# Relative attention: TensorE's loop border moved behind the values, ScalarE's q and k work spread over odd steps, copies of probabilities walked by head

**Profile.** One profiled execution on the slowest core, in us unless ns is written; L12 is line 12 of the kernel. 1 busy time (PEld: TensorE's weight loads), 2 busy tenths in 40 slices (PEclk: granted clock), 3 DMA queues, 4 the chain that ended last, 5 costly groups with the idle time before them and its releaser, 6 DMA issues. The chain is left out here.

```text
span 4533.2 us, 121903 instructions
## 1 busy us (share of the span) xinstructions
PE 4071.7 (90%) x40028; PEld 2818.2 (62%) x40028; DVE 3002.3 (66%) x10724; ACT 2557.7 (56%) x6589; POOL 1290.8 (28%) x1690
## 2 busy tenths in 40 slices
PE   4888886989998789999999998888999999999887
PEld 3666664667775566666666665445767776777543
DVE  6888886556675555555555554996665665656698
ACT  4898886312222256666666665224666666666522
POOL 2122112222232333333333333112333333333211
PEclk9999998989999899999999998998999999999999
DMA  5433443000000021111111112000000000000000
GB/s 102 37 37 35 37 37 32 0 8 0 0 0 3 9 26 23 23 23 23 23 23 23 23 23 30 1 0 20 1 1 1 1 1 1 1 1 1 11 16 19
DMA packets 137177, 76.40 MB, mean 17 GB/s; under 512 B 10896, under 2 KB 135216, under 8 KB 136368
## 3 DMA queue, kind: packets, MB, share of 16 engines
q1 hardware_dynamic: 136880, 72.44, 12.9%
HBM read 14.74 MB, written 4.19 MB: 4 GB/s over the span
## 5 line engine op out<-in xcount | busy, mean ns | idle before, releaser
L2121 PE MATMUL banks<-r_kt,r_spread 128*32 128x256 f32 x8224 | 617.0, 390 | 54.1 <-ACT r_prob L1920 24.0
L1920 ACT ACTIVATE r_prob<-banks,r_nmax 128x256 f32<-128x256 f32 x1026 | 462.1, 519 | 327.1 <-DVE r_nmax L2003 318.6
L675 POOL TENSOR_SCALAR c_prob<-c_prob,c_share 128x128 f32<-128x128 f32 (+1 forms) x1024 | 423.9, 425 | 758.0 <-DVE c_share L792 757.9
L2003 DVE TENSOR_REDUCE r_nmax<-banks 128x2 f32<-128x512 f32 x513 | 353.3, 689 | 346.3 <-PE banks L2127 333.3
L718 ACT ACTIVATE c_prob<-c_sc,c_nmax 128x128 f32<-128x128 f32 (+1 forms) x1028 | 456.2, 446 | 42.1 <-DVE c_nmax L782 40.9
L373 ACT ACTIVATE a_prob<-a_sc,a_nmax 128x256 f32<-128x256 f32 x1026 | 450.1, 504 | 49.0 <-DVE a_nmax L445 42.4
L445 DVE CUSTOM_DVE_ANT_0 a_sc<-banks,a_bias 128x256 f32<-128x256 f32 x1028 | 388.2, 418 | 110.7 <-PE banks L545 87.7
L782 DVE CUSTOM_DVE_ANT_0 c_sc<-banks,c_mask 128x128 f32<-128x128 f32 (+1 forms) x1028 | 323.6, 352 | 126.0 <-PE banks L877 67.6
L2010 DVE COPY r_pt<-banks 128x512 f32<-128x512 f32 x256 | 275.6, 1076 | 125.3 <-PE banks L2137 125.3
L2137 PE MATMUL banks<-ident,r_prob 128*128 128x128 f32 x2048 | 336.5, 287 | 0.0
L555 PE MATMUL banks<-ident,a_prob 128*128 128x128 f32 x2048 | 316.6, 278 | 16.0 <-DVE a_pt L455 6.6
(11 more groups left out here) (283 smaller groups left out, 8646.0 us busy)
## 6 DMA issues: line engine op xcount, KB each, us to landing
a_stack<-a_parts SPq DMA_DIRECT2D x408, 64.0 KB
r_stack<-r_parts SPq DMA_DIRECT2D x408, 64.0 KB
x_stream<-in_x SPq DMA_DIRECT2D x8, 512.0 KB, 7.3
a_bias<-in_a_bias SPq DMA_DIRECT2D x4, 1024.0 KB, 8.2
out<-x_stream SPq DMA_DIRECT2D x16, 256.0 KB, 2.3
g_w<-in_g_w SPq DMA_DIRECT2D x2, 512.0 KB
f_w<-in_f_w SPq DMA_DIRECT2D x4, 128.0 KB
g_w_in<-in_g_in SPq DMA_DIRECT2D x2, 256.0 KB
```

The lines of the kernel that those rows point to most:

```text
L675: ins = nc.gpsimd.tensor_scalar(prob[:, at, span], prob[:, at, span], 0.0, share[:, at, t:t + 1], ALU.add, ALU.mult)
L1920: ins = nc.scalar.activation(prob[:, s % 2, i, :], ps_s[:, s % 2, i * SEQ:(i + 1) * SEQ], ACT.Exp, bias=nmax[:, s % 2, i:i + 1], scale=-1.0)
L2003: nc.vector.tensor_reduce(nmax[:, s % 2, :], ps_s[:, s % 2].rearrange("p (i k) -> p i k", i=2), AX.X, ALU.min).then_inc(m_done, 1)
L2121: nc.tensor.matmul(ps_s[row:row + width, s % 2, i * SEQ:(i + 1) * SEQ], spread[:, u, q0 + j].rearrange("p h t -> p (h t)"), kt[:, u, :], s ...
```

**Old kernel.**

| | us |
|---|---|
| median of 3 runs | 4517.0 |
| lowest and highest | 4509.39, 4521.51 |
| the profiled execution | 4535.01, its span 4533.2 |
| TensorE busy over the span | 4071.7 (90%) |
| VectorE busy | 3002.3 (66%) |
| ScalarE busy | 2557.7 (56%) |
| mean granted TensorE clock | 0.97 |

**Reference program.**

```python
def _L1_attn_a_ref(x, Wq, bq, Wk, bk, Wv, bv, Wo, bo, rel_emb):      # x: [32, 256, 128]
    NUM_HEADS = 16
    MAX_REL_POS = 128
    ...
    Q = proj(Wq, bq)
    K = proj(Wk, bk)
    V = proj(Wv, bv)
    pos = jnp.arange(S)
    rel_idx = jnp.clip(pos[None, :] - pos[:, None], -MAX_REL_POS, MAX_REL_POS) + MAX_REL_POS
    E = rel_emb[rel_idx]
    scores = (jnp.einsum('bnqd,bnkd->bnqk', Q, K) + jnp.einsum('bnqd,qkd->bnqk', Q, E)) * inv_sqrt_d
    attn = jax.nn.softmax(scores, axis=-1)
    out = jnp.einsum('bnqk,bnkd->bnqd', attn, V)
    out = out.transpose(0, 2, 1, 3).reshape(B, S, H)
    return out @ Wo.T + bo
...
x = x + _L0_attn_a_ref(_layernorm(x, axis=-1), ...)
x = x + _L0_ffn_ref(_layernorm(x, axis=-1), ...)
x = x + _L0_attn_b_ref(_layernorm(x, axis=-1), ...)
x = x + _L0_ffn_ref(_layernorm(x, axis=-1), ...)
x = x + _L1_attn_a_ref(_layernorm(x, axis=-1), ...)                  # the stage that the change touches
x = x + _L1_ffn_ref(_layernorm(x, axis=-1), ...)
x = x + _L1_attn_b_ref(_layernorm(x, axis=-1), ...)
x = x + _L1_ffn_ref(_layernorm(x, axis=-1), ...)
```

**Modification.** TensorE's `batch` now begins with the transposes of step 1 and ends with the values of its own batch, the transposes of the next batch's step 0 and the scores of its step 3. The order of TensorE's work is the same as before within the 32 batches; only the place of the function's border, and so of the loop border, is another. Ahead of the loop the scores of step 2, the transposes of step 0 and the scores of step 3 are written out; at the end of the stage the scores of steps 2 and 3 and the transposes of step 0 of a batch that does not exist are made as well, with a maxima and an exps for them. x is transposed at step 8 and q, k and v are projected at step 10 by the new numbering.

ScalarE's copies of q (into `split_q`, into `parts` and into `qt`) go to steps 11 and 13 and the copy of k to step 15, where the copies of k and q were at step 14 and the split copies at step 15. GpSimd's `split` waits for q alone. The copies of the probabilities go through the same elements with the query innermost, where the head was innermost.

```diff
--- before.py
+++ after.py
@@ -1812,8 +1812,8 @@
 
         weights, preset, bq_ready, table_chain, table_done, pool_chain, dve_chain = (
             sem(n) for n in ("weights", "preset", "bq_ready", "table_chain", "table_done", "pool_chain", "dve_chain"))
-        xh_done, xt_ps, xt_sb, qk_ps, v_ps, qk_sb, v_sb, parts_done, stacked, spread_done = (
-            sem(n) for n in ("xh_done", "xt_ps", "xt_sb", "qk_ps", "v_ps", "qk_sb", "v_sb", "parts_done", "stacked", "spread_done"))
+        xh_done, xt_ps, xt_sb, qk_ps, v_ps, qk_sb, v_sb, q_sb, parts_done, stacked, spread_done = (
+            sem(n) for n in ("xh_done", "xt_ps", "xt_sb", "qk_ps", "v_ps", "qk_sb", "v_sb", "q_sb", "parts_done", "stacked", "spread_done"))
         s_ready, m_done, e_done, t_done, ce_done, co_done, av_done, o_done, f_ps, f_done, at_ps, at_sb, y_ps, y_used = (
             sem(n) for n in ("s_ready", "m_done", "e_done", "t_done", "ce_done", "co_done", "av_done", "o_done", "f_ps", "f_done",
                              "at_ps", "at_sb", "y_ps", "y_used"))
@@ -1823,10 +1823,10 @@
         table32, table_rest = (prob[:, k].rearrange("p i k -> p (i k)")[:, 0:REL_W] for k in range(2))
         table_parts = [stack[:, 1, 2 * k:2 * k + 2].rearrange("p h q -> p (h q)")[:, 0:REL_W] for k in range(3)]
         def to_pt(s):
-            return pt[:, :, :, s * 2 * UQ:(s + 1) * 2 * UQ].rearrange("p k m q -> p k q m")
+            return pt[:, :, :, s * 2 * UQ:(s + 1) * 2 * UQ]
 
         def from_ps(s):
-            return ps_t[:, s % 2].rearrange("p (k q m) -> p k q m", k=TPB, m=NH * TPB)
+            return ps_t[:, s % 2].rearrange("p (k q m) -> p k m q", k=TPB, m=NH * TPB)
 
         take_roots, take_rstd = rstd_steps(c, "r_", double=False)
         block = ctx.enter_context(nc.Block())
@@ -1862,7 +1862,7 @@
             nc.gpsimd.memset(va[:, :, :, :, DH:DH + 1], 1.0).then_inc(preset, 1)
 
             def split(n, u):
-                pool.wait_ge(qk_sb, n + 1)
+                pool.wait_ge(q_sb, n + 1)
                 if later(n):
                     pool.wait_ge(stacked, STACK * n)
                 if later(n, 2):
@@ -1892,24 +1892,28 @@
                     act.wait_ge(v_ps, n - 1)
                 nc.scalar.activation(xt[:, u], ps_xt, ACT.Copy).then_inc(xt_sb, 1)
 
-            def copy_qk(n, u):
-                act.wait_ge(qk_ps, n + 1)
-                if later(n):
-                    act.wait_ge(spread_done, n)
-                    act.wait_ge(stacked, STACK * n)
+            def copy_split(n, dst):
+
+                for side in range(2):
+                    own_tile = slice(side * P, (side + 1) * P)
+                    nc.scalar.activation(dst[:, side, own_tile], ps_qk[:, own_tile], ACT.Identity, bias=bqk[:, 0:1], scale=scale)
+
+            def copy_q(n, part):
+                if part == 0:
+                    act.wait_ge(qk_ps, n + 1)
+                    if later(n):
+                        act.wait_ge(spread_done, n)
+                    copy_split(n, split_q)
+                else:
+                    if later(n):
+                        act.wait_ge(stacked, STACK * n)
+                    copy_split(n, parts[:, 0])
+                    nc.scalar.activation(qt[:, :], ps_qk[:, 0:SEQ], ACT.Identity, bias=bqk[:, 0:1], scale=scale).then_inc(q_sb, 1)
+
+            def copy_k(n, u):
                 if later(n, 2):
                     act.wait_ge(s_ready, STEPS * (n - 1))
-                nc.scalar.activation(kt[:, u, :], ps_qk[:, SEQ:2 * SEQ], ACT.Identity, bias=bqk[:, 1:2])
-                nc.scalar.activation(qt[:, :], ps_qk[:, 0:SEQ], ACT.Identity, bias=bqk[:, 0:1], scale=scale)
-
-            def copy_split_q(n):
-
-                for dst in (split_q, parts[:, 0]):
-                    for side in range(2):
-                        own_tile = slice(side * P, (side + 1) * P)
-                        ins = nc.scalar.activation(dst[:, side, own_tile], ps_qk[:, own_tile], ACT.Identity,
-                                                   bias=bqk[:, 0:1], scale=scale)
-                ins.then_inc(qk_sb, 1)
+                nc.scalar.activation(kt[:, u, :], ps_qk[:, SEQ:2 * SEQ], ACT.Identity, bias=bqk[:, 1:2]).then_inc(qk_sb, 1)
 
             def exps(n, s):
                 h = n * STEPS + s
@@ -1952,30 +1956,33 @@
                     if s == 0 and later(n):
                         outputs(n - 1)
                     if s == 1 and not later(n):
-                        copy_qk(1, 1)
-                        copy_split_q(1)
+                        copy_q(1, 0)
+                        copy_q(1, 1)
+                        copy_k(1, 1)
                     if s % 2 == 0 and s:
                         copy_pt(n, s - 1)
                     if s == 4 and later(n):
                         copy_att(n - 1)
-                    if s == 10:
+                    if s == 9:
                         copy_xt(n + 2, u)
-                    if s == STEPS - 2:
-                        copy_qk(n + 2, u)
+                    if s in (11, 13):
+                        copy_q(n + 2, (s - 11) // 2)
                     if s == STEPS - 1:
-                        copy_split_q(n + 2)
+                        copy_k(n + 2, u)
 
             copy_xt(0, 0)
             act.wait_ge(weights, n_weights)
             nc.scalar.mul(bqk[:, 0:1], bqk[:, 0:1], scale).then_inc(bq_ready, 1)
             act.wait_ge(bq_ready, 1)
             act.wait_ge(preset, 5)
-            copy_qk(0, 0)
-            copy_split_q(0)
+            copy_q(0, 0)
+            copy_q(0, 1)
+            copy_k(0, 0)
             copy_xt(1, 1)
             exps(0, 0)
             each_pair(act, c["batches"], batch)
             copy_pt(c["batches"] - 1, STEPS - 1)
+            exps(c["batches"], 1)
             outputs(c["batches"] - 1)
             copy_att(c["batches"] - 1)
 
@@ -2067,6 +2074,7 @@
             each_pair(dve, c["batches"], batch)
             last = c["batches"] - 1
             step, settle, steps = chain(dve, dve_chain, last * 3)
+            maxima(last + 1, 1)
             divide(last, step, settle)
             add_result(last)
             dve.wait_ge(summed, last + 1)
@@ -2112,6 +2120,7 @@
                 if s == 0:
                     pe.wait_ge(stacked, STACK * (n + 1))
                     pe.wait_ge(spread_done, n + 1)
+                    pe.wait_ge(qk_sb, n + 1)
                 if s >= 2 or later(n):
                     pe.wait_ge(e_done, h - 1)
                 for i in range(2):
@@ -2177,23 +2186,24 @@
                 ins.then_inc(y_ps, 1)
 
             def batch(n, u):
-                for s in range(STEPS):
-                    scores(n, u, s + 2) if s + 2 < STEPS else scores(n + 1, 1 - u, s + 2 - STEPS)
-                    if s == 0 and later(n):
-                        for g in range(NG):
-                            values(n - 1, 1 - u, g)
+                for s in range(1, STEPS):
                     transpose_p(n, s)
+                    scores(n, u, s + 3) if s + 3 < STEPS else scores(n + 1, 1 - u, s + 3 - STEPS)
                     if s == 2 and later(n):
                         transpose_out(n - 1)
                     if s == 4 and later(n):
                         transpose_att(n - 1)
                     if s == 6 and later(n):
                         project_out(n - 1)
-                    if s == 9:
+                    if s == 8:
                         transpose_x(n + 2)
-                    if s == 11:
+                    if s == 10:
                         project_qk(n + 2, u)
                         project_v(n + 1, 1 - u)
+                for g in range(NG):
+                    values(n, u, g)
+                transpose_p(n + 1, 0)
+                scores(n + 1, 1 - u, 3)
 
             transpose_x(0)
             pe.wait_ge(weights, n_weights)
@@ -2204,10 +2214,11 @@
             pe.wait_ge(table_done, 1)
             scores(0, 0, 0)
             scores(0, 0, 1)
+            scores(0, 0, 2)
+            transpose_p(0, 0)
+            scores(0, 0, 3)
             each_pair(pe, c["batches"], batch)
             last = c["batches"] - 1
-            for g in range(NG):
-                values(last, last % 2, g)
             transpose_out(last)
             transpose_att(last)
             project_out(last)
```

**After the run.** The edit cost 2.3% of the run time.

| | before | after |
|---|---|---|
| median, us | 4519.26 (4509.39 to 4527.76) | 4623.18 (4615.82 to 4630.78) |
| profiled execution, its span, us | 4535.01, 4533.2 | 4626.63, 4624.9 |
| ratio to before | | 1.0231, interval 1.0207 to 1.0255 |

The changed kernel is 2.3% slower, about 104 us. The loss lies in the relative-attention stage: from the first values of the first batch to those of the last, 31 batches apart, 1160.1 us became 1271.4 us, 111.3 us more. The rest of the profiled execution was 19.6 us shorter; 15 us of that lie ahead of the stage, in code that the change does not touch, and in the eight profiles of this case that part took 1549 to 1570 us.

The account below looks back on a forecast made before the run. The prediction took TensorE to bound the stage's steady part, a step every 1.81 us. It summed 4517.0 - 13.8 (idle before the values) + 3 (extra work at the stage's end) = 4506 us, range 4484 to 4526 us.

Parts of the forecast that it names:

- The change keeps TensorE's order of work: Relative-attention stage: TensorE's tasks were to follow each other as before; no time of its own in the sum.
- The hole at the jump is moved, not removed; its 33.5 us stay: Loop's jump: TensorE's 14 idle times, 2.4 us each, were to move behind the values, their 33.5 us left as they are.
- The strongest way to the other side: the jump falls into the stacking DMAs: Jump about 6 us after the last transposes, amid stacking DMAs: 2 us more at each of 15 jumps would give 4536 us.
- Nearly all of the 13.8 us before the values come back: Batch borders without a jump: TensorE's 17 idle times before the values, 13.8 us, nearly all won by ScalarE's earlier last copy.
- The end of the stage gets 3 us more: End of the stage: scores twice and transposes once for a batch that is not there, about 3 us more.

**Why the prediction was wrong.**

The forecast was 4506 us, a little faster; the kernel took 4623.18 us against 4519.26, a ratio of 1.0231. The main cause is the place to which TensorE's loop border went: with the border alone put back, the changed kernel took 4560.63 us (1.0074), and the stage was 68.5 us shorter, of the 111.3 it had gained in length. 46.7 us of that come from a second standstill at each jump, which depends on where the loop's first instruction lies. The second cause is TensorE's order of work: with the output's tasks ahead of the scores again, the changed kernel took 4579.08 us, and the stage was 50.8 us shorter. The rest of the change is a small gain: with it alone the kernel took 0.9979 of its time before, and the stage 1152.6 us, 7.5 less. The order of work cost nearly the same at either border: 50.3 us with the border where it was (1202.9 against 1152.6) and 50.8 with it moved. So the parts can be added up: 1160.1 - 7.5 + 50.3 + 68.5 = 1271.4 us, what the stage took.

**"The change keeps TensorE's order of work."** This step failed, by misreading the diff. The scores, transposes and values do follow each other as before. The old loop wrote the scores of step s+2, the transposes of step s and then the output's task; the new one writes the transposes of step s, the scores of step s+3 and then the task. So the task went behind one more set of scores, while VectorE and ScalarE kept the place at which they wait for it. Both work in order: VectorE stood 1.54 us before its reciprocal with ready scores behind it, and TensorE then waited 91 times, 42.8 us, for exponentials. Putting three calls back brought the periods without a jump from 37.15 to 35.49 us.

**"The hole at the jump is moved, not removed; its 33.5 us stay."** This step failed too, and cost most. The hole is time in which TensorE has no instructions, and how much there is of it depends on where the jump lands. TensorE stood 75.2 us after the change, in two holes at each of 14 jumps. The second comes after about 20 instructions of the loop. Moving the loop's start by 32 instructions, with idle transposes ahead of the stage and nothing else, removed it: 4585.20 us and 46.7 us less in the stage. The counterproof is as large: 232 idle instructions ahead of the stage, as many as the change puts ahead of the loop, gave the kernel before the second hole at all 14 jumps and 52.2 us more in the stage (4588.09 us, a ratio of 1.0141, in which the idle instructions themselves are about 14 us).

The instruction queue shows how this goes. At a jump of the kernel before, from 2271 to 2275 us, it moved two pieces of 16,384 bytes: one in the hole, and the next 3 us later, while TensorE had work:

```profile
DMA packets 2, 0.03 MB, mean 8 GB/s; under 512 B 0, under 2 KB 0, under 8 KB 0
## 3 DMA queue, kind: packets, MB, share of 16 engines
q8 instruction: 2, 0.03, 3.6%
```

In both kernels the second transfer began about 0.5 us after TensorE had resumed on the first piece, at 12 or more of the 14 jumps. Before the change TensorE still had instructions of the first piece; after it the second piece was needed at once, so TensorE stood for both. The Trainium skill, page "Runtime: NRT & Kernel Launch", section "Instruction fetch mechanics", states the rule: instructions come in blocks of 16 KiB, 256 instructions, fetched ahead in sequence, and a taken branch to a target that is not held has to wait for that block. The runs agree in each point they can show: pieces of 16,384 bytes, a branch of 3.3 to 3.9 us before the change, and a second hole that goes and comes with a shift of the code.

The length of the loop seems to matter too. The kernel before has shorter loops in its other stages, and TensorE's branch there took at most 0.24 us. In a later stage, from 3255 to 3965 us, a round has some 1,120 of TensorE's instructions in the trace, where the relative attention's has some 2,240, and the branch took 0.21 us:

```profile
L186 PEldq COMPARE_BRANCH  x11: 207/208/208, 3255.2 to 3965.2; - x11
```

The pieces on the queues tell the same, in 240 us of the relative attention and in 240 us of that stage, where TensorE's queue, q8, moved none:

```profile
q8 instruction: 31, 0.51, 0.9%
```

```profile
q14 instruction: 16, 0.13, 0.2%
```

So the long loop's instructions are moved anew in every round, some ten pieces for each pair of batches, and the shorter loop's are not. No run changed the length of a loop alone.

**The clock.** The longer standstill has a second price that the forecast left out. TensorE was granted 1.2 GHz behind all 14 jumps, for most of the 6.8 us behind the one shown; before, it was 7 of 14 jumps and 3.2 us behind the one shown. A period of the changed kernel with a jump cost 8.6 us more than one without, of which the two holes are 5.4 (75.2 / 14); the remaining 3.2 us are put down to the slow matmuls and the restart of the chain, which no run separates.

**"The strongest way to the other side: the jump falls into the stacking DMAs."** The collision is real: the DMAs' share in the first hole was about 0.6, one branch took 4.5 us and two 5.9, and at two other jumps the second piece came so late that the second hole was over 5 us. But it is small. With the DMAs started behind the jump, no branch took over 3.7 us and the stage was 13.5 us shorter, about 1 us a jump where 2 had been named; the kernel's time did not move (4627.05 us), since that edit also brings the stage's first scores 8 us later. As the explanation of 104 us it fell.

**"Nearly all of the 13.8 us before the values come back."** Right as a mechanism, too large as a gain. With the rest of the change alone that wait was down to one of 0.7 us, but the stage gained 7.5 us. The trace accounts for about what is missing: TensorE was granted 1.2 GHz behind 12 of 14 jumps there, behind 7 before, and the periods that followed such jumps were longer, by some 8 us more in all than before. The copies also became shorter with their new walk, 704 ns on VectorE and 597 on ScalarE, from 1077 and 1085; what part of the gain is theirs no run separates.

**"The end of the stage gets 3 us more."** From the start of the last values to the end of TensorE's last matmul of the stage the two profiles are alike (9.5 us before, 9.0 after), with most of the extra work in that time after the change; nothing of the 104 us lies there.

Of the border's 68.5 us, the landing explains 46.7 and the DMAs 13.5, which leaves some 8 us. The two overlap, as 6.2 of the 13.5 us are time in the second hole (30.8 us, 24.6 with the DMAs later), and no run had both edits, so that 8 to 15 us stay open. That the values no longer follow the jump is a possible reason that wasn't tried.

**What to carry to other kernels.**

When a long loop's border is moved, rotating the loop is not neutral even where the order of work stays: look at how many instructions follow the jump before the engine stands again, and try the loop's start at a few offsets with idle instructions ahead of it. They are not free where the engine is waited for: 32 delayed the first scores by 2.5 us here, 232 by 14. See too whether the loop is so long that each jump waits for instructions: half as many in a round brought no such wait in this kernel. When a step's parts are written in another order, compare for every task what stands between it and the task before, and check it against the place where the other engines, which work in order, wait for it. Judge a change of several parts part by part: here one part was worth -0.2% and was hidden under two that cost 2.5%.

**What the runs showed of the hardware.**

- A backward jump of TensorE took 3.3 to 3.9 us here in a loop with some 2,240 instructions a round, of which 2.2 to 2.8 us were idle matmul time, and 0.21 us in a loop with some 1,120; the other engines' jumps, in loops with far fewer instructions, took under 0.1 us. When the second piece of 16,384 bytes was needed about 20 instructions behind the jump, the jump cost 3.3 us more, and with the loop's start 32 instructions further on that was gone.
- DMA traffic of the kernel's own, at a share of about 0.6, went with a branch of 4.5 us and two of 5.9 in 14 jumps and left the others at 3.3 to 3.9 us; with the traffic moved behind the jump none was over 3.7 us.
- Behind standstills of 2.2 to 2.8 us at a jump TensorE's granted clock fell to 1.2 GHz at 7 of 14 jumps before the change (0.50 of full speed from 2274.2 to 2277.4 us); behind two standstills in a row it fell at all 14 (0.51 from 2241.2 to 2248.0 us).
- The copy of 128x512 fp32 from PSUM into a tile where one order jumps 512 bytes at every element and the other writes runs of 8 elements took 1077 and 704 ns on VectorE, 1085 and 597 ns on ScalarE. The faster order reads PSUM at a stride. The Trainium skill, page "Advanced Engine Details and Errata", section "Memory Cachelines", says that accesses which go to another 16-byte line of SBUF each time cost more. The measured order agrees with that on the SBUF side: the walk that left the line at every write was the slower one, though its reads of PSUM were in sequence.
